# Attention scores in two fp32r parts on half of the array's rows, and a new order of the projections, in an attention and mixture-of-experts block on 8 cores

## The diff under test

Each operand of a score is now split in two fp32r parts, and a score is three products in 48 contraction rows (56 and 58 with mask and maxima rows). The first half of the heads has its rows on partitions 0 to 63, the second on 64 to 127, and keys and masks are there twice. The scores of slot 0 alternate between the two halves; its query rows are made in place, by matmuls whose weights are Wq spread over three copies with a zero gap, instead of being copied by DMAs; those of the other slots are still copied, as 4-byte elements. Mask and key constants enter by a matmul too. x comes in three pieces (256, 256 and 512 columns), all asked for at once. V is projected with tokens on the partitions, 16 small matmuls in place of 16 rows of the key projection, a DMA and a transpose. The projections are items of the scheduler's plan. GpSimd makes both parts of the early weights; ScalarE made the first. The matmuls that fill pauses after the projections and among the early scores are gone, and 27 of 34 ahead of them are left.

```diff
-Q_PART = (0, 0, 0, 1, 1, 2)
-K_PART = (0, 1, 2, 0, 1, 0)
-HIGH = Q_PART.count(0)
-SROWS = 16 * len(Q_PART)
+HALVES = 2
+Q_PART = (0, 0, 1)
+K_PART = (0, 1, 0)
+ROWG = P // HA
+SROWS = HD * len(Q_PART)
 CROWS = 2 * SLOTS
 XROWS = SROWS + CROWS
-MROWS = XROWS + PARTS
+MROWS = XROWS + HALVES
+KVW = P + HD
+KPACK = KC * KVW + 2
...
-BEFORE, BETWEEN, AMONG = 34, 10, 1
-FILLED = 26
-SPANS = 2
-KSPAN, QSPAN = T // SPANS, NTOK // SPANS
+BEFORE = 27
+SPAN = (2 * P, 2 * P, 4 * P)
+SPAN_AT = (0, 2 * P, 4 * P)
+SPANS = len(SPAN)
+SPAN_OF = (0, 1, 2, 2)
+QG = 4
+PROJ = [("k", 0, 0)] + [("q", 0, g) for g in range(QG)] + [("k", 1, 0), ("s", 1, 0), ("s", 1, 1), ("k", 2, 0), ("s", 2, 0), ("s", 2, 1), ("v", 0, 0)]
+PBANKS = 5
+LOWS = len(PROJ) - 1
...
+    first = [[unit for unit in units if unit[0] == n] for n in range(HA)]
+    return [unit for pair in zip(*first) for unit in pair] + units[sum(map(len, first)):]
...
+        def copy_row(engine, s, a, row):
+            dst = qs[a * ROWG + row * HD:a * ROWG + (row + 1) * HD, :, own_of(s)]
+            engine.dma_start(dst.bitcast(F32), qp[s, a][:, Q_PART[row]].bitcast(F32)).then_inc((low_rows if Q_PART[row] else high_rows)[s, a], 16)
...
+                    sp.dma_start(xt[i][:], xT[:, KC * SPAN_AT[i]:KC * (SPAN_AT[i] + SPAN[i])].rearrange("p (c n) -> p c n", c=KC)).then_inc(x_loaded[i], 16)
+                sp.dma_start(ident[:], ident_d).then_inc(ident_loaded, 16)
+                for i in range(1, SPANS):
                     for a in range(HA):
...
-                        for row in range(HIGH):
+                        sp.wait_ge(high_done, PROJ.index(("s", i, a)) + 1)
+                        for row in range(2):
                             copy_row(sp, i, a, row)
...
                 def project(i):
...
-                    for a in range(HA):
...
+                    kind, s, g = PROJ[i]
+                    bank, x = proj_bank[i], xt[s]
+                    own = lambda c: x[:, c].rearrange("p (j t) -> p j t", t=2 * P)[:, :, HALF:HALF + P]
+                    pe.wait_ge(x_loaded[s], 16)
+                    if i >= PBANKS:
+                        pe.wait_ge(low_done_, i - PBANKS + 1)
+                    if kind == "k":
+                        if s == 0:
+                            pe.wait_ge(kpack_loaded, 16)
+                            pe.wait_ge(rows_loaded, 16)
+                        dst = bank[:, 0:SPAN[s]]
                         for c in range(KC):
...
-                    for c in range(KC):
...
+                            nc.tensor.matmul(dst, wkv[:, c, 0:P], x[:, c], start=(c == 0), stop=False)
+                        at_keys = slice(P + SPAN_AT[s], P + SPAN_AT[s] + SPAN[s])
+                        last = nc.tensor.matmul(dst, rows[:, 0:P], rows[:, at_keys], start=False, stop=True)
+                    elif kind == "q":
+                        if g == 0:
+                            pe.wait_ge(wq_spread, len(Q_PART))
+                            pe.wait_ge(wq_zero, 1)
+                        for n in range(HH // QG):
+                            dst = bank[:, n * P:(n + 1) * P]
+                            for c in range(KC):
+                                pair = wqr[:, c, g * (HH // QG) + n].rearrange("p a r d -> p (a r d)")
+                                nc.tensor.matmul(dst, pair, own(c), start=(c == 0), stop=False)
+                            last = nc.tensor.matmul(dst, rows[0:CROWS, 0:P], rows[0:CROWS, P + T:], start=False, stop=True)
+                    elif kind == "s":
+                        pe.wait_ge(wq_loaded, 16)
+                        dst = bank[:, 0:SPAN[s] // 2].rearrange("p (j t) -> p j t", t=P)
+                        for c in range(KC):
+                            half = wq[:, c, g].rearrange("p d h -> p (d h)")
+                            last = nc.tensor.matmul(dst, half, own(c), start=(c == 0), stop=(c == KC - 1))
+                    else:
+                        pe.wait_ge(x_loaded[SPANS - 1], 16)
+                        for kb in range(KB):
+                            sk = next(n for n in reversed(range(SPANS)) if SPAN_AT[n] <= kb * P)
+                            pe.wait_ge(x_loaded[sk], 16)
+                            k0 = kb * P - SPAN_AT[sk]
+                            for c in range(KC):
+                                last = nc.tensor.matmul(bank[:, kb * HD:(kb + 1) * HD], xt[sk][:, c, k0:k0 + P], wkv[:, c, P:KVW],
+                                                        start=(c == 0), stop=(c == KC - 1))
+                    last.then_inc(proj_done, 1)
...
+                        pe.wait_ge(ident_loaded, 16)
+                        pe.wait_ge(m_split, HALVES * (n + 1))
+                        parts = mparts[:, n].rearrange("p c h -> p (c h)").bitcast(F32)
+                        nc.tensor.matmul(bank[0:HALVES * HH, 0:P], parts, ident[:], start=True, stop=True).then_inc(ring_ready, 1)
                         return
                     if r == 0:
...
-                    if r == RB - 1:
...
+                        pe.wait_ge(marks_loaded, 16)
+                    pe.wait_ge(low_done_, PROJ.index(("k", SPAN_OF[j], 0)) + 1)
+                    pe.wait_ge(low_done_, rows_item(j, a, unit[0][0]) + 1)
+                    if j:
+                        pe.wait_ge(high_rows[SPAN_OF[j], a], 16 * Q_PART.count(0))
+                        pe.wait_ge(low_rows[SPAN_OF[j], a], 16 * Q_PART.count(1))
+                        pe.wait_ge(qrow_loaded, 16 * HA)
+                    at_x = slice(a * ROWG, a * ROWG + XROWS)
                     for h, k0, keys, col in unit:
                         diag = k0 + keys == (2 * j + 2) * P
...
+                        last = nc.tensor.matmul(bank[:, col:col + keys], qs[at_x, h, slot(j)], ks[at_x, k0:k0 + keys], start=True, stop=not diag)
                         if diag:
                             own = col + keys - P - HALF
...
+                            nc.tensor.matmul(bank[:, own:own + HALF], upper(a), tri_q(a), start=False, stop=False)
+                            last = nc.tensor.matmul(bank[:, own + HALF:own + P], lower(a), tri_q(a), start=False, stop=True)
...
+                    at_m = slice(a * ROWG, a * ROWG + MROWS)
+                    keys = ks[at_m, kb * P:(kb + 1) * P]
                     if kb == 2 * j + 1:
                         late_q = slice(j * P + HALF, (j + 1) * P)
                         view = bank[:].rearrange("p (h t) -> p h t", h=HH)
...
+                        nc.tensor.matmul(view, keys, qs[at_m, :, late_q], start=True, stop=False)
+                        last = nc.tensor.matmul(view, upper(a), tri_k(a, HH), start=False, stop=True)
                     else:
                         view = bank[:].rearrange("p (h t) -> p h t", h=STRIPS)
-                        h0 = a * HH + i * STRIPS
...
+                        last = nc.tensor.matmul(view, keys, qs[at_m, i * STRIPS:(i + 1) * STRIPS, slot(j)], start=True, stop=kb < 2 * j)
                         if kb == 2 * j:
...
+                            last = nc.tensor.matmul(view[:, :, 0:HALF], lower(a), tri_k(a, STRIPS), start=False, stop=True)
...
-                keep_busy(ring[0], BETWEEN)
                 for kind, *step in PLAN:
-                    if kind == "ring":
+                    if kind == "proj":
+                        project(*step)
+                    elif kind == "ring":
                         maxima_unit(*step)
-                        if step[0] == V_AT:
-                            turn_v()
-                        if RB <= step[0] < FILLED:
-                            if step[0] == RB:
...
-                            keep_busy(misc, AMONG)
...
+                def high(i):
+                    kind, s, g = PROJ[i]
+                    act.wait_ge(proj_done, i + 1)
+                    bank = proj_bank[i]
+                    if kind == "k":
+                        dst, src = kh[:, SPAN_AT[s]:SPAN_AT[s] + SPAN[s]], bank[:, 0:SPAN[s]]
+                    elif kind == "q":
+                        dst = qh[:, g * (HH // QG):(g + 1) * (HH // QG)].rearrange("p n t -> p (n t)")
+                        src = bank[:, 0:P * HH // QG]
+                    elif kind == "s":
+                        dst, src = qp[s, g][:, 0], bank[:, 0:SPAN[s] // 2]
+                    else:
+                        dst, src = vs[:, :, 0:HD], bank[:, 0:KB * HD].rearrange("p (k d) -> p k d", k=KB)
+                    nc.scalar.copy(dst, src).then_inc(high_done, 1)
...
+                act.wait_ge(wq_loaded, 16)
+                nc.scalar.copy(wqr[:, :, :, :, 0], wq[:].rearrange("p c a d h -> p c h a d")).then_inc(wq_spread, 1)
...
+                def low(i):
+                    kind, s, g = PROJ[i]
+                    dve.wait_ge(high_done, i + 1)
+                    bank = proj_bank[i]
+                    if kind == "k":
+                        dve.wait_ge(kpack_loaded, 16)
+                        cols = slice(SPAN_AT[s], SPAN_AT[s] + SPAN[s])
```

(75 more changed lines are left out.)

254 lines of the change are left out of this document (88 added, 166 removed).

## The program it belongs to

```python
def _L0_attn_ref(x, Wq, Wk, Wv, Wo):     # x: 4 x 1024 x 256
    q = (x @ Wq).reshape(Bx, Tx, N_HEADS, HEAD_DIM).transpose(0, 2, 1, 3)
    k = x @ Wk
    v = x @ Wv
    attn = jnp.einsum('bhqd,bkd->bhqk', q, k) * scale
    attn = jnp.where(causal[None, None], -jnp.inf, attn)
    weights = jax.nn.softmax(attn, axis=-1)
    out = jnp.einsum('bhqk,bkd->bhqd', weights, v)
    return out.transpose(0, 2, 1, 3).reshape(Bx, Tx, Dx) @ Wo
...
x = _layernorm(x + attention(x)); x = _layernorm(x + moe(x))
```

## The kernel as it stood

| | |
|---|---|
| time, median of 3 runs (lowest, highest) | 254.62 us (252.34, 255.1) |
| span of the profiled execution's slowest core | 235.7 us |
| spans of all cores | 229.8 to 235.7 us |
| busy, share of the span: PE, PEld | 208.3 us (88%), 153.6 us (65%) |
| busy: DVE, ACT, POOL | 155.7 us (66%), 103.4 us (44%), 86.8 us (37%) |
| PE busy and granted clock, 0 to 10 us | 6.15 us, 1.00 |
| 10 to 20 us | 6.77 us, 0.74 |
| 20 to 30 us | 7.84 us, 0.92 |
| 30 to 105 us (five stretches of 15 us) | 71.05 us, 1.00 |
| DVE busy, 30 to 90 us | 53.15 us |
| experts' first matmuls (`scored` from `xr` and `wg`) | 107.94 us |
| chain that ended last, by engine | PE 72%, DMA 9%, DVE 8%, issue 6%, ACT 2% |

### One profiled run, no edit

One profiled execution on the slowest core, in us unless ns is written; L12 is line 12 of the kernel. 1 busy time (PEld: TensorE's weight loads), 2 busy tenths in 40 slices (PEclk: granted clock), 3 DMA queues, 4 the chain that ended last, 5 costly groups with the idle time before them and its releaser, 6 DMA issues.

```text
span 235.7 us, 5735 instructions; the slowest of 8 cores (229.8 to 235.7 us)
## 1 busy us (share of the span) xinstructions
PE 208.3 (88%) x1684; PEld 153.6 (65%) x1684; DVE 155.7 (66%) x309; ACT 103.4 (44%) x197; POOL 86.8 (37%) x109
## 2 busy tenths in 40 slices
PE   6649679999999999898799799997999999999950
PEld 5426435565553445457699588885778879899940
DVE  0143889998989796002748928988456366989854
ACT  2123226559687556892233343332232344445300
POOL 0464554457747502000000529853223332354022
PEclk9976999999999999999999999889999999999995
DMA  5499926341412060500000400625000002200002
GB/s 91 112 144 152 209 79 201 84 131 22 131 63 70 1 104 3 201 3 3 3 3 0 118 18 0 185 83 135 3 0 0 6 0 67 71 0 0 3 0 90
DMA packets 8549, 15.24 MB, mean 65 GB/s; under 512 B 2253, under 2 KB 5453, under 8 KB 8520
## 3 DMA queue, kind: packets, MB, share of 16 engines
q1 hardware_dynamic: 6376, 8.44, 14.7%
q0 software_dynamic: 2000, 6.05, 11.8%
q10 hardware_dynamic: 144, 0.38, 0.8%
HBM read 13.53 MB, written 0.52 MB: 60 GB/s over the span
## 4 chain that ended last, share of the span: by engine, by line
PE 72%; DMA 9%; DVE 8%; issue 6%; ACT 2%; POOL 1%; POOLq 0%; DVEq 0%; ACTq 0%; SPq 0%
PE ring L649 19%; PE scored L649 16%; PE ring L530 8%; PE pv L579 8%; DMA xt<-in_xT 6%; PE scored L555 6%; DMA vstack<-vT 2%; PE misc L618 1%; PE misc L678 1%; PE pv L678 1%; PE ring L492 1%; PE ring L534 1%; PE misc L505 1%; PE pv L489 1%; DVE oh L950 1%
## 5 line engine op out<-in xcount | busy, mean ns | idle before, releaser
L649 PE MATMUL scored<-xr,wg 128*128 128x512 f32 (+1 forms) x270 | 55.5, 356 | 0.4 <-issue 0.4
L873 DVE TENSOR_REDUCE mx<-ring 128x1 f32<-128x512 f32 (+1 forms) x80 | 51.2, 683 | 4.5 <-PE ring L534 2.0
L649 PEld LDWEIGHTS scored<-xr,wg 128*128 128x128 f32 x270 | 43.7, 190 | 7.5 <-issue 0.9
L753 ACT ACTIVATE pr<-scored 128x512 f32<-128x512 f32 x72 | 39.7, 599 | 18.0 <-PE scored L555 8.9
L649 PE MATMUL ring<-wd,hr 128*128 128x256 f32 x288 | 39.6, 295 | 0.1
L649 PEld LDWEIGHTS ring<-wd,hr 128*128 128x128 f32 x288 | 37.3, 190 | 0.9 <-issue 0.4
L1128 POOL TENSOR_TENSOR wg<-stage,wg 128x768 fp32r<-128x768 f32 x16 | 29.2, 1833 | 16.4 <-ACT wg L807 16.2
L530 PE MATMUL ring<-ks,qs 104*128 104x512 bf16 (+1 forms) x96 | 30.1, 344 | 3.6 <-ACT vT L812 1.9
L1017 DVE SCALAR_TENSOR_TENSOR ga<-th,scored 128x512 f32<-128x512 f32 (+1 forms) x30 | 17.3, 577 | 20.6 <-ACT th L793 20.4
L799 ACT CAST hr<-hf 128x512 fp32r<-128x512 f32 x24 | 14.9, 620 | 32.4 <-DVE hf L1031 23.6
L793 ACT ACTIVATE th<-scored 128x512 f32<-128x512 f32 (+1 forms) x30 | 15.4, 512 | 27.5 <-PE scored L649 27.4
(11 more groups left out here) (166 smaller groups left out, 244.1 us busy)
## 6 DMA issues: line engine op xcount, KB each, us to landing
stage<-in_guT POOLq DMA_DIRECT2D x8, 384.0 KB, 3.8
stage<-in_guT SPq DMA_DIRECT2D x8, 384.0 KB, 3.6
stage<-in_dT SPq DMA_DIRECT2D x5, 384.0 KB, 3.3
stage<-in_dT POOLq DMA_DIRECT2D x3, 384.0 KB, 3.5
xt<-in_xT SPq DMA_DIRECT2D x2, 512.0 KB, 7.3
qs<-qp SPq DMA_DIRECT2D x12, 64.0 KB, 6.5
qs<-qp POOLq DMA_DIRECT2D x12, 64.0 KB, 6.4
sel<-in_sel POOLq DMA_DIRECT2D x1, 576.0 KB, 6.2
```

Of the source, the lines that this page charges most:

```text
L649: last = nc.tensor.matmul(dst, lhs(a, c), rhs(b, c), start=(first and i == 0), stop=(stop and i == len(pairs) - 1))
L753: nc.scalar.activation(pr[x % NPR][:], scored[x % RB][:], ACT.Exp, scale=SCALE).then_inc(exp_done, 1)
L873: nc.vector.tensor_reduce(dst, bank[:, 0:len(unit) * keys].rearrange("p (n k) -> p n k", k=keys), AX.X, ALU.max).then_inc(ring_free, 1)
```

## Forecast, written ahead of the run

It took x's arrival (15.8 us), then VectorE's maxima, then ScalarE's exps waiting on TensorE's scores as limits up to the experts; 254.6 - 6 - 2.5 - 4.5 + 0.5 = 242.1, predicted as 242 us, 234 to 250 us.

## Timing with the edit

The edit cost 29.5% of the run time.

| | before | after |
|---|---|---|
| median (lowest, highest), five runs each | 254.62 us (252.34, 255.73) | 328.92 us (328.81, 329.84) |
| ratio, 95% interval | | 1.295 [1.289, 1.302] |
| span of the profiled execution's slowest core | 235.7 us | 327.2 us |
| mean granted clock of the cores | 0.959 to 0.974 | 0.712 to 0.745 |
| maxima on VectorE, start of the first and the last | 25.5, 90.7 us | 22.2, 162.3 us |

What follows compares the result with a forecast made beforehand.

Steps and rivals of the forecast that it cites:

- The whole sum: Whole kernel: 254.6 - 6 - 2.5 - 4.5 + 0.5 = 242.1 us, the 0.5 being V's small matmuls.
- The case that it gave for a slower kernel: Early weights late from GpSimd, or fp32r scores 30% slower (12.8 us): 261 us; slower by over 1% had chance 0.08.
- The start: Before slot 1: first maximum near 16 us, slot 0's eight units done before copied rows at about 24; 6 us saved.
- Scores on half of the rows: Attention scores on TensorE: overlap where halves adjoin, and pauses' matmuls go, cutting the waits of maxima and exps.
- VectorE's maxima: Maxima in the attention: of the 3.9 us that they waited, 2.5 go.
- ScalarE's exps: Exps in the attention: of the 14.9 us that ScalarE waited on scores from TensorE, 4.5 go.
- Experts and tail: After the attention: they stay as long as they are.

Runs made afterwards that it cites:

- that last kernel: The changed kernel with all scores on 120 to 124 rows, waits once for each chain, and GpSimd's first three splits ahead of its first weight cut: 267.1 us.

## Afterwards

### Why the prediction was wrong

The main cause of the slowdown is TensorE's clock. In the changed kernel it was granted 0.50 of full speed (1.2 GHz) through most of the attention, although the engine was busy (15.00 us of 15 from 75 to 90 us, 59.3 of 60 from 120 to 180 us), because its score matmuls and masks use only a 64-row half of the array at a time. In the kernel before, cutting the scores' contraction to 64 rows and nothing else made the clock 0.50 from 30 to 75 us on all eight cores and the time 294.9 us, against 238 to 241 us uncut. With 72 rows the clock was 1.00 from 30 to 105 us on four cores and from 60 us on all, and the attention ended at 103.0 to 115.5 us instead of 149.2 to 161.2. In the changed kernel, zeros that stretch the scores to 120 rows brought the mean clock from 0.71 to 0.75 up to 0.86 to 0.90 and took 19 us off the attention, or 23 once the semaphore waits were thinned. At the start it was something else: before the scores began the clock had fallen, and the projections did not bring it back. With the filler matmuls of the kernel before put back, six of eight cores kept 1.00 until 30 us and ended the attention at 180.5 to 182.9 us instead of 189.6 to 195.1. Together that is some 30 us of the 85 (my estimate, 19 to 23 and about 11). Two other costs are each nearly as large as that of the rows: six semaphore waits ahead of most items of maxima scores (an item fills one bank), 18 to 22 us, and GpSimd's order, 18 us.

Point by point, as the prediction put it:

- The whole sum took TensorE at full speed and a score matmul at its old cost or less. It had no term for the clock, and this is the step that failed. The maxima's 512 columns took 665 ns on average between 20 and 130 us, and 748 ns after that, instead of 380. The Trainium skill, page "TensorE: Matmul & The Clock Gate", section "What's actually happening", says that idleness is the throttled state and that activity of the array releases it. Here TensorE was busy for 15.00 us of 15 in the profile and stayed at 0.50.
- The case that it gave for a slower kernel had fp32r scores slower than bf16 ones, at 261 us, or GpSimd late with the weights. Its first half is partly right: in a kernel whose scores were padded with zeros to 120 rows, bf16 operands took 15 us off the attention (one execution; that kernel leaves out the third parts of the products). The loss of 74 us is far beyond the 12.8 us that this case put on it. In its second half the engine was right and the reason wrong. GpSimd did not deliver weights late; its cuts of the weights stood ahead of the split of the maxima that TensorE waited for, TensorE paused from 45.5 to 55.5 us, and putting the first three splits ahead gave 18.3 us in the padded kernel with thinned waits.
- The start was to save 6 us: the first maximum near 16 us, and the second slot of 128 query rows ready at about 24. The first maximum came at 22.2 us, and that slot's first at 45.6. The table of mask and key constants landed only at 10.2 us, the clock had fallen by then, and the four query projections of the first slot, spread and zero-padded, and the others after them ran at half clock until 39 us. Where the fillers kept the clock at 1.00, on six cores, the second slot's first maximum came at 35.1 to 36.7 us. This term was -6 us and came out as a loss of 20 us (45.6 against the 25.5 at which maxima started before), less the maxima of the first slot done meanwhile; some 10 of the 20 are the clock (my estimate, from those six cores).
- Scores on half of the rows were to overlap where the halves adjoin. They do: among the first slot's scores two matmuls of 256 columns, each 0.58 us long, lie within 0.61 us, so they start 0.03 us apart. The Trainium skill, the same page, section "The mechanism", has such tiles overlap; the trace agrees. But only the first slot alternates the halves.
- VectorE's maxima were to wait 2.5 us less and ScalarE's exps 4.5. The waits grew, from 3.9 (61 maxima, 34 to 105 us) to 37.3 us for all 80, and from 18.0 to 77.1 us. A part of that is a cost that the prediction did not have: six semaphore waits ahead of each item of the maxima's scores (after the first slot) instead of four. Made once for each chain (a slot with one half of the heads) they took 18 us less of attention in the changed kernel.
- Experts and tail were to stay as long as they are. Nearly: 134.2 against 127.8 us.
- The sum started from 254.6 us, but its rows were read from an execution of about 237 us. That does not touch its differences; it makes the true loss larger, about 91 us by the spans.

Rows, waits and GpSimd's order together take back 59.2 of the 85.1 us by which the attention grew (193.0 to 133.8). Of the other 25.9 us some 9 to 11 are the clock in the projections: the one core of that last kernel that had 1.00 from 20 to 30 us ended the attention at 124.5 us, the other seven at 133.7 to 136.0. What makes up the rest was not measured separately. Nor is it known what about the 64 rows keeps the clock down. A matmul next to one on 128 rows starts some 0.11 us late in the 64-row trace, but from 57.7 to 64.0 us the changed kernel had no such neighbours and stayed at 0.50.

### What to carry to other kernels

Before contracting over 64 rows or fewer to save TensorE's time, look whether the clock holds: put the same matmuls on 64 and on 72 rows, and read the granted clock by stretch, not the busy share. Fewer and shorter products gained nothing here while they ran at 1.2 GHz; zeros in further rows cost no columns. Read more than the slowest core: the fillers looked useless on it, and six of the other seven cores ended the attention 18 to 21 us sooner than it did. A static order that was planned with one clock breaks at another: here a split behind a weight cut cost 18 us, and waits that only the first item of a chain needs cost 18 to 22 us.

### What the runs showed of the hardware

- Eight contraction rows decided the clock: in the same bf16 kernel 64 rows gave 0.50 from 30 to 75 us, with PE busy 15.00 us of 15, and 72 gave 1.00, with 14.5 to 14.9 us (on one core; all eight had 1.00 from 60 to 105 us).
- A bf16 matmul on 64 rows next to one on 128 rows starts some 0.11 us later than its columns explain, in either direction (0.33 us for 256 columns, 0.22 us for 128, at half clock); on 72 rows nothing is added (0.11 and 0.05 us at full clock). The Trainium skill, page "TensorEngine Tiling (Array Packing)", section "Key Properties", says that a change of the tiling mode drains the engine; the trace fits that, without proving it.
- Waits ahead of which the profile shows nothing outstanding are not free for TensorE: with eight ahead of each maxima item its sequencer gaps there were 34.9 us, with most of them gone 8.3 us, and the attention was 21.7 us shorter.
- Seven more filler matmuls ahead of the projections and ten ahead of the first maxima item, on 128 rows, went with a clock of 1.00 from 0 to 30 us on six of eight cores; without them all eight had 0.50 from 20 to 30 us. One filler in each of 23 items among the 56-row scores did not hold the clock after that (0.50 to 0.86 from 45 us on).
- In the same execution a core that had 1.00 from 20 to 30 us, through the projections, ended the attention 9 to 11 us before the seven that had 0.50 (124.5 against 133.7 to 136.0 us).
